# Three reorderings in an attention and mixture-of-experts kernel: pads behind the row loads, the last scatters between the first sends, and a gate's exponential inside the roots

### What does this kernel compute?

```python
xa = batch_norm(x @ Wm_attn.T);  q, k, v = split(xa)
y = softmax(causal(q @ k.T / sqrt(C))) @ v @ W_proj.T @ Wm_proj.T
x = layernorm(x + y)
probs = softmax(ln(x) @ router_w.T + router_b)
topw, topi = top_k(probs, 2);  gates = topw / sum(topw)
ys[e] = gelu(ln_e(x) @ W1[e].T + B1[e]) @ W2[e].T + B2[e]
out = layernorm(x + sum_e gates[e] * ys[e])
```

### What was edited?

On SyncE the pads for the second group go from in front of loads 16, 18 and 20 (4, 2 and 2 of them) to behind loads 21 to 28, one each. On GpSimd the sends of tiles 0, 1 and 2 come behind the scatters of batches 29, 30 and 31, each between two of them, in place of all behind the last. On ScalarE the exponential of batch k - 4's gate goes from before the softmax exponentials of step k to between the logarithms and the exponential of the roots of batch k - 2.

```diff
-            PADS_AHEAD = {XR: 4, XR + 2: 2, XR + 4: 2}
-            assert sum(PADS_AHEAD.values()) == E
...
-            experts = iter(range(E))
             for j in range(BY_SP, NTILE0):
-                if j == XR:
+                load_rows(j)
+                if j >= NTILE0 - E:
                     sp.wait_ge(s_pad, 1)
                     sp.wait_ge(s_pad2, 1)
-                for _ in range(PADS_AHEAD.get(j, 0)):
-                    pad(next(experts), False)
-                load_rows(j)
+                    pad(j - (NTILE0 - E), False)
...
+            BETWEEN = 3
             for b in range(NB):
                 scatter(b)
                 if b == NB0:
                     second_pads()
-            for j in range(CARRY_AHEAD):
-                carry(j)
-            for j in range(N1):
+                if b == NB - BETWEEN:
+                    for j in range(CARRY_AHEAD):
+                        carry(j)
+                if b >= NB - BETWEEN:
+                    first_pass(b - (NB - BETWEEN))
+            for j in range(BETWEEN, N1):
                 first_pass(j)
...
-            def roots(b):
+            def roots(b, gated=None):
...
                 act.activation(lnv[:, s, :, 0], var, ACT.Ln, bias=eps_1[:],
                                scale=1.0 + EPS_FFN).then_inc(s_ln, 1)
+                if gated is not None:
+                    gate(gated)
                 act.wait_ge(s_ln, b + 1)
...
-                if has[4]:
-                    gate(k - 4)
...
                 if has[2]:
-                    roots(k - 2)
+                    roots(k - 2, k - 4 if has[4] else None)
```

### Where does the old version spend its time?

One profiled execution on the slowest core, in us unless ns is written; L12 is line 12 of the kernel. 1 busy time (PEld: TensorE's weight loads), 2 busy tenths in 40 slices (PEclk: granted clock), 3 DMA queues, 4 the chain that ended last, 5 costly groups with the idle time before them and its releaser, 6 DMA issues.

```text
span 418.0 us, 14557 instructions
## 1 busy us (share of the span) xinstructions
PE 401.7 (96%) x3446; PEld 387.0 (93%) x3446; DVE 282.0 (67%) x1674; ACT 324.5 (78%) x832; POOL 320.2 (77%) x605
## 2 busy tenths in 40 slices
PE   8999999999997999999999999999999999999990
PEld 8968899998796999999999999999999999999990
DVE  3444799999999676665555555446766666567664
ACT  1228799999897778788888787888788888888862
POOL 7000288898888888888888878748888888788886
PEclk9999999999998999999999999999999999999997
DMA  9999611111115424544444455542334333334211
GB/s 236 317 403 391 152 42 49 47 43 47 42 48 158 106 64 134 143 125 125 123 130 121 131 168 158 146 123 85 105 97 116 101 99 112 98 97 115 72 34 44
DMA packets 45491, 51.69 MB, mean 124 GB/s; under 512 B 6611, under 2 KB 37075, under 8 KB 45411
## 3 DMA queue, kind: packets, MB, share of 16 engines
q1 hardware_dynamic: 37312, 31.46, 27.4%
q0 software_dynamic: 7728, 18.51, 13.1%
q10 hardware_dynamic: 370, 0.80, 0.6%
HBM read 28.23 MB, written 21.72 MB: 120 GB/s over the span
## 4 chain that ended last, share of the span: by engine, by line
PE 64%; DVE 17%; POOL 8%; issue 7%; ACT 1%; DMA 1%; DVEq 0%; SPq 0%; POOLq 0%
PE bank L878 24%; PE bank L893 23%; POOL r_z L616 5%; POOL out L622 4%; PE bank L695 3%; PE bank L868 3%; DVE x_all L1267 3%; DVE st L1279 2%; DVE lg L1240 2%; DVE masked L1216 2%; PE bank L686 2%; DVE ix L1295 2%; PE bank L744 1%; DMA x_all<-x 1%; PE bank L735 1%
## 5 line engine op out<-in xcount | busy, mean ns | idle before, releaser
L878 PE MATMUL bank<-xT 128*128 128x128 f32 x1136 | 151.5, 277 | 0.0
L893 PE MATMUL bank<-w2T,xT 128*128 x1136 | 150.3, 275 | 0.4 <-DVE yt L1441 0.4
L878 PEld LDWEIGHTS bank<-xT 128*128 128x128 f32 x1136 | 138.8, 193 | 0.1
L893 PEld LDWEIGHTS bank<-w2T,xT 128*128 128x128 f32 x1136 | 138.2, 192 | 0.6 <-issue 0.6
L930 ACT ACTIVATE xT<-w1T,zero_col 128x512 f32 x139 | 100.4, 722 | 41.5 <-issue 36.0
L1441 DVE TENSOR_TENSOR yt<-bank,b_bc 128x128 f32<-128x128 f32 x142 | 41.4, 292 | 90.5 <-PE bank L893 81.9
L622 POOL DMA_INDIRECT out<-xT,xg x71 | 75.6, 1065 | 17.4 <-issue 16.3
L609 POOL DMA_INDIRECT queue<-xT,xg x71 | 72.1, 1015 | 16.8 <-POOL idle L607 14.9
L1071 ACT ACTIVATE xT<-bank 128x512 f32<-128x512 f32 x142 | 82.1, 578 | 2.2 <-PE bank L878 2.2
L588 POOL DMA_INDIRECT queue<-x_all x64 | 62.3, 974 | 11.7 <-issue 7.1
L930 ACT ACTIVATE xT<-bank,one_col 128x128 f32<-128x128 f32 x142 | 52.1, 367 | 9.0 <-PE bank L868 3.6
(11 more groups left out here) (227 smaller groups left out, 727.4 us busy)
## 6 DMA issues: line engine op xcount, KB each, us to landing
xg<-queue SPq DMA_DIRECT2D x71, 129.5 KB, 2.2
xg<-queue SPq DMA_DIRECT2D x71, 67.5 KB, 1.9
x_all<-x SPq DMA_DIRECT2D x16, 256.0 KB, 6.0
xT<-x_t SPq DMA_DIRECT2D x8, 512.0 KB, 10.4
w1r<-w_t SPq DMA_DIRECT2D x8, 256.0 KB, 6.5
w2T<-w_t SPq DMA_DIRECT2D x8, 256.0 KB, 11.3
queue<-xT,xg POOLq DMA_INDIRECT x71, 2.9
out<-xT,xg POOLq DMA_INDIRECT x71, 2.4
```

The source lines that it names most:

```text
L878: last = mm(bank[2 + s][:, h * P:(h + 1) * P], w1c[:, (q - 1) % WR, h * P:(h + 1) * P], xgT[:, s, :], start=True, stop=True)
L893: last = mm(bank[4 + s][:, 0:P], hs[:, s, h, :], w2T[:, bass.ds(e, 1), h, :].rearrange("p a d -> p (a d)"), start=(h == 0), stop=(h == HC ...
```

### How long did it take before?

| what | value |
|---|---|
| median of 3 runs | 420.59 us (419.72 to 421.09) |
| the profiled execution | 419.72 us, span 418.0 us |
| TensorE busy | 401.7 us (96%) |
| VectorE busy | 282.0 us (67%) |
| ScalarE busy | 324.5 us (78%) |
| GpSimd busy | 320.2 us (77%) |
| granted TensorE clock, mean | 0.990 |

### Faster or slower?

The edit cost 0.68% of the run time.

The changed kernel takes 423.27 us (median of 5 runs, 422.93 to 423.85) against 420.02 us before (419.50 to 421.09): a ratio of 1.0068, interval 1.0047 to 1.0091. It is slower by about 3 us, outside the range that was given. Seven more runs of it took 421.95 to 424.90 us. The profiled execution took 423.76 us, with a span of 422.0 us.

What follows compares the result with a forecast made beforehand. The prediction took TensorE as full in attention and expert passes, with VectorE also full in attention. ScalarE's gate move gained about 0.5 us, the GpSimd and SyncE edits nothing: 420.59 - 0.5 = 420.1 us, range 418.7 to 421.3.

Steps and rivals of the forecast that it cites:

- the range that was given: Whole kernel: 418.7 to 421.3 us around an expected 420.1 us.
- The step that failed: SyncE, expert passes: pads behind loads 21 to 28 cost about a load's time each, inside a tile's 1.88 us.
- the sum: Whole kernel: 420.59 - 0.5 = 420.1 us; only the ScalarE gain is subtracted.
- earlier loads were worth nothing: SyncE, expert passes: TensorE never idled with loads from 20 on at 168.51 us, so earlier loads gain nothing.
- the mechanism: ScalarE, attention: the gate fills some 0.1 us of the roots' gap between second Ln and next instruction.
- the gain: Attention: 0.1 us in a few batches from 80 to 123 and 0.2 us at the end, about 0.5 us.
- the first two sends: GpSimd: same work in another order, so the sends of tiles 0 and 1 come earlier; nobody waits for it.
- some 5 us was forecast: GpSimd: the last scatters come some 5 us later, work that nobody waits for.
- The rival that was named: Attention: gate delays roots 0.1 us a batch, VectorE's logits wait in 28 steps; 2.8 us more, 423.4 us; slower: chance 0.12.

### Why was the prediction wrong?

**Main cause.** The kernel became slower because SyncE, which issues all row loads, was given 8 pad transfers at a time when it was the slowest link. A load and a pad took it 2.48 us, a tile takes TensorE 1.88 us, and load 29 had to wait 2.32 us more for the last pad to land. With the pads alone put back in front of loads 16, 18 and 20, the kernel took 421.10 us in place of 423.27; with every pad issued twice it took 432.75 us, so that 8 more issues cost some 9.5 us. The DMA engines themselves were no busier than before: 0.45 of the time from 160 to 190 us, against 0.47.

The profiles, one of each kernel, show how load 29 sets the end (us from tile 7's transpose, early in the expert passes, to the issue of load 29, and from there to the last group of matmuls):

| kernel | to load 29 | from load 29 to the end |
|---|---|---|
| before | 32.37 | 227.11 |
| changed, pads back in front of loads 16, 18 and 20 | 34.07 | 226.40 |
| changed, pads behind loads 17 to 24 | 38.37 | 223.95 |
| before, with the SyncE edit alone | 40.84 | 220.89 |
| changed, without the ScalarE edit | 42.05 | 220.87 |
| changed, without the GpSimd edit | 42.37 | 221.10 |
| changed | 43.07 | 220.79 |
| changed, every pad issued twice | 52.02 | 220.66 |

In the five kernels with the pads behind loads 21 to 28 the second part is the same to 0.44 us: the later load 29, the later the end. In the kernel before, load 29 went out some 6 us earlier than it had to.

**The step that failed** was that pads behind loads 21 to 28 "cost SyncE about a load's time each, inside a tile's 1.88 us", so that they were put at nothing in the sum. A pad does cost about a load's time, some 1.2 us, but load and pad together do not fit into 1.88 us: the sentence holds the pad alone against the tile and leaves out the load. The trace of the kernel before had the price. Six loads back to back took 5.96 us there, 1.12 us from one to the next, and so 2.24 us for a load and a pad at that pace. Later on, where pads and loads of the second group alternate, it has the pair itself (SyncE's queue, the kernel before: start, duration, line, transfers; L437 is a pad, L444 a load):

```profile
242.16 0.35 SPq L437 DMA_DIRECT2D queue<-pad_rows  x1
243.28 0.34 SPq L444 DMA_DIRECT2D xg<-queue  x1
244.38 0.35 SPq L437 DMA_DIRECT2D queue<-pad_rows  x1
```

That is 2.22 us from pad to pad, above a tile's 1.88. There it costs nothing: TensorE is busy for all 40.00 us from 220 to 260. I also left out the wait of load 29 for all pads, though the code says it: with the pads behind the last eight loads, nothing covers the landing.

On this, the Trainium skill's page "DMA: Bandwidth & Descriptors", section "Issuing engines are not separate DMA queues", says that the sequencer's time to start a DMA is usually small relative to the DMA itself. Here it was 1.2 us, register loads included, beside 2.01 us until load 29 had landed, and it was the issues that piled up. The same page of the Trainium skill, under "Anatomy of one DMA", puts the fixed cost of a transfer at about 2 us, mostly completion (stated for GpSimd's transfers); the pad's 2.32 us and the load's 2.01 us are of that size.

**The early loads were worth something after all, as lead.** I reasoned that TensorE did not idle before, so that earlier loads were worth nothing, and I took all the pads to lie between load 16 and load 20. Four of the eight went out ahead of load 16 (SyncE's queue, the kernel before):

```profile
153.72 3.69 SPq L437 DMA_DIRECT2D queue<-pad_rows  x4
...
160.67 1.89 SPq L437 DMA_DIRECT2D queue<-pad_rows  x2
...
166.24 1.47 SPq L437 DMA_DIRECT2D queue<-pad_rows  x2
```

Those four cost nothing, as SyncE had to wait for load 16's slot anyway: it went out at 158.19 us, and at 158.04 with the SyncE edit alone, which has no pad ahead of it. The other four put load 21 back to 169.63 us, from 166.44. TensorE did not feel it, since no pad followed: loads 20 to 26 went out every 1.12 us, and load 29 at 180.27 us, 10.36 us earlier than in the changed kernel. The change left the idle time ahead of load 16 empty and put the pads into the catching up.

**ScalarE: the mechanism was right, the gain was not there, and a side effect was missed.** The gate does fill the gap in front of the roots' Exp (0.32 us between Ln and Exp with the gate in it, 0.31 us without). Attention, from the start of its first to that of its last matmul of `xT` by `MT`, took 123.49 - 29.18 = 94.31 us before and 124.25 - 30.04 = 94.21 us after: 0.1 us, where I counted on 0.5. The other profiles agree: 94.20 to 94.22 us in four kernels with the gate moved, 94.24 and 94.30 us in two without. But each gate comes later in its step, and GpSimd's first scatter waits for the first one: 24.0 us where it was 22.1. GpSimd has hardly any idle time after that, so sends come later too: the third send began at 160.31 us after and 157.78 us before. Of these 2.5 us 0.86 us are there at attention's first such matmul already, ahead of any edit. By itself the move is small: with the pads put back, and this move and GpSimd's edit left in, the loss is -0.02 to 0.34%. Together with the pads it seems to count, since the row of pads starts when a send has freed the slot of load 21: the pads alone cost 0.32% (0.14 to 0.49), the pads and the gate's move 0.78% (0.47 to 1.09). The two intervals only just overlap.

**GpSimd: right for the first two sends, not further.** They began 6.46 and 2.08 us earlier (148.05 and 154.10 us after, 154.51 and 156.18 before), and the last scatter 6.4 us later, where some 5 us was forecast. But from the third on the sends came later, and that is the gate's move: counted from attention's first such matmul, the third send began after 128.60 us before, 130.27 us in the changed kernel, 129.94 us without its GpSimd edit and 128.63 us without its ScalarE edit. So the interleaving hardly delays the sends. Whether it costs the kernel anything is open: without the ScalarE edit it took 423.51 us, but the interval of that ratio, 1.0040 to 1.0172, reaches from about half the loss to more than the whole. The gate's move is thus enough, beside the pads, for the whole loss, but not shown to be needed for it.

**The rival that was named** gave 423.4 us, close to the measured time, but by another road: the moved gate delays each batch's roots, and VectorE waits for them in all 28 steps. Attention did not get longer, so that is not what happened. The number is a coincidence.

### What carries over to other kernels?

An engine that issues transfers has a pace of its own: count the issues per tile, each with its register loads and gaps (about 1.2 us here), and compare the sum with the time the consumer needs for a tile. Put side transfers where the issuing engine waits anyway, not where it is catching up, and keep them well ahead of any wait for their completion. And a change that delays the first item of a saturated engine, as the gate did for GpSimd, delays all that comes behind it, even if the place it left gains nothing.

### What else the runs showed

Whether the costs add up cannot be told from the times: the pads alone made 0.32% (0.14 to 0.49), the other two edits without the pads 0.16% (-0.02 to 0.34), all three 0.68% (0.47 to 0.91). The sum of the first two, 0.48%, is within what the intervals allow.

TensorE's granted clock fell in some executions at the start of the expert passes and not in others. In three of the eight profiles it did. Here are the kernel before and, behind it, that kernel with the SyncE edit alone, which changes nothing up to this stretch (window, length, busy time and instructions of TensorE, its weight loads, VectorE, ScalarE and GpSimd, granted clock, DMA share, GB/s):

```profile
123.00:135.00 12.00, 9.22 (x69) 7.94 (x68) 10.80 (x89) 9.30 (x40) 10.71 (x15) 0.91 0.48 138
```
```profile
123.00:135.00 12.00, 9.30 (x79) 8.09 (x78) 11.75 (x99) 9.30 (x42) 10.68 (x16) 1.00 0.47 138
```

The mean of 0.91 is a fall to the lower of the two levels: from 126 to 132.9 us TensorE was busy for 4.12 of 6.90 us, and from 133 to 136 us it was granted 0.50, which is 1.2 GHz, before it went back to 1.00, which is 2.4 GHz. From tile 1's to tile 2's transpose it took 4.73 us in the profile of before (132.57 to 137.30) and 3.03 us in that of the changed kernel (133.34 to 136.37), whose clock stayed at 1.00. A comparison of single profiles across this stretch is uncertain by that much. Those from tile 7's transpose on begin behind it, and the losses in per cent rest on the repeated times.
